# The last token tile finished and stored in column halves, with the last norm's coefficients made on ScalarE

**Profiler page.** One profiled execution on the slowest core, in us unless ns is written; L12 is line 12 of the kernel. 1 busy time (PEld: TensorE's weight loads), 2 busy tenths in 40 slices (PEclk: granted clock), 3 DMA queues, 4 the chain that ended last, 5 costly groups with the idle time before them and its releaser, 6 DMA issues.

```text
span 1000.7 us, 13435 instructions; the slowest of 8 cores (995.1 to 1000.7 us)
## 1 busy us (share of the span) xinstructions
PE 933.4 (93%) x4864; PEld 424.0 (42%) x4864; DVE 507.7 (51%) x878; ACT 322.7 (32%) x433; POOL 64.6 (6%) x105
## 2 busy tenths in 40 slices
PE   1688999999999999999969999999999999999993
PEld 1344444444444444444423444444444444444441
DVE  6677564533615447888866767604224334021221
ACT  2666642232232213555572232102103332311110
POOL 6001000000000010111110000001000000000000
PEclk9899999999999999999979999999999999999996
DMA  7745288495873298455558877903114442001111
GB/s 156 199 93 138 67 200 228 149 225 106 250 178 125 86 144 95 104 98 105 113 119 293 271 246 256 299 2 120 39 64 158 134 157 88 1 32 64 60 36 43
DMA packets 53266, 133.63 MB, mean 134 GB/s; under 512 B 21584, under 2 KB 22224, under 8 KB 51664
## 3 DMA queue, kind: packets, MB, share of 16 engines
q1 hardware_dynamic: 42816, 96.61, 31.7%
q0 software_dynamic: 10096, 36.01, 19.0%
q10 hardware_dynamic: 288, 0.14, 0.1%
HBM read 134.66 MB, written 12.58 MB: 147 GB/s over the span
## 4 chain that ended last, share of the span: by engine, by line
PE 72%; DVE 13%; DMA 8%; issue 3%; ACT 2%; SPq 0%; DVEq 0%; POOL 0%; ACTq 0%; POOLq 0%
PE PP L814 22%; PE PP L775 20%; PE PP L568 10%; PE PP L551 9%; DVE ST L1091 3%; DMA STG<-wfc 3%; DVE ST L1093 3%; PE PP L585 2%; DMA Y<-Z 2%; PE PP L604 2%; DMA scr_q<-MXC 2%; PE PP L611 1%; PE PP L791 1%; DVE ZT L1337 1%; DVE ZT L1334 1%
## 5 line engine op out<-in xcount | busy, mean ns | idle before, releaser
L775 PE MATMUL PP<-Y,WB 128*128 128x512 bf16 x1024 | 231.1, 384 | 8.3 <-ACT H L1029 6.5
L814 PE MATMUL PP<-WPJ,H 128*128 128x512 bf16 x896 | 197.8, 379 | 0.0
L775 PEld LDWEIGHTS PP<-Y,WB 128*128 128x128 bf16 x1024 | 98.6, 99 | 132.7 <-issue 21.9
L814 PEld LDWEIGHTS PP<-WPJ,H 128*128 128x128 bf16 x896 | 87.4, 98 | 106.3 <-issue 1.3
L1278 DVE TENSOR_SCALAR STG<-STG,QS 128x1024 f32<-128x1024 f32 x96 | 72.1, 751 | 99.2 <-PE PP L775 69.1
L1029 ACT ACTIVATE H<-PP,COLS,QS 128x1024 bf16<-128x1024 f32 x64 | 73.7, 1199 | 147.9 <-PE PP L791 147.9
L1091 DVE BATCH_NORM_STATS2 ST<-PP 128x6 f32<-128x512 f32 x32 | 22.1, 690 | 147.6 <-PE PP L822 147.4
L1249 DVE TENSOR_TENSOR U<-PP,U 128x512 bf16<-128x512 f32 x64 | 42.9, 691 | 102.9 <-ACT U L919 70.0
L1232 DVE TENSOR_REDUCE MXP<-STG 128x1 f32<-128x1024 f32 x64 | 75.7, 1212 | 18.1 <-DMA STG<-wfc 11.9
L911 ACT ACTIVATE V<-PP 128x512 bf16<-128x512 f32 x64 | 38.0, 595 | 96.0 <-PE PP L551 95.7
L919 ACT ACTIVATE U<-PP,COLS 128x512 bf16<-128x512 f32 x64 | 43.9, 686 | 62.6 <-PE PP L568 62.6
(11 more groups left out here) (148 smaller groups left out, 971.6 us busy)
## 6 DMA issues: line engine op xcount, KB each, us to landing
STG<-wfc SPq DMA_DIRECT2D x96, 512.0 KB, 4.9
STG<-wpj SPq DMA_DIRECT2D x64, 512.0 KB, 5.4
STG<-x SPq DMA_DIRECT2D x16, 512.0 KB, 10.3
out<-OUT POOLq DMA_DIRECT2D x16, 512.0 KB, 3.0
XB<-x POOLq DMA_DIRECT2D x16, 256.0 KB, 5.5
scr_x<-XB POOLq DMA_DIRECT2D x16, 256.0 KB, 5.5
X2T<-scr_x POOLq DMA_DIRECT2D x16, 256.0 KB, 3.9
WA<-wv POOLq DMA_DIRECT2D x2, 1024.0 KB, 14.1
```

The lines of the kernel that those rows point to most:

```text
L775: m = pe.matmul(ps[:, nh * 512:(nh + 1) * 512], WF[:, (o1 % 4) * 1024 + c * 128: (o1 % 4) * 1024 + (c + 1) * 128], y_at(h, c, nh * 512, 51 ...
L814: pe.matmul(ps[:, nh * 512:(nh + 1) * 512], H[:, f * 1024 + i * 128: f * 1024 + (i + 1) * 128], wpj_at(f)[:, nh * 512:(nh + 1) * 512], sta ...
```

**Starting point.**

| what | value |
|---|---|
| time, median of 3 runs | 1003.86 us (1003.79 to 1005.17) |
| the profiled execution: its own time | 1002.36 us |
| its span, on the slowest core (core 5) | 1000.7 us (cores 995.1 to 1000.7) |
| TensorE busy | 933.4 us (93%) |
| VectorE, ScalarE, GpSimd busy | 507.7, 322.7, 64.6 us |
| granted TensorE clock, mean of each core | 0.980 to 0.984 |
| PE, VectorE, ScalarE busy from 954.5 to 968.8 us (one tile of the last stage) | 14.30, 3.43, 1.41 us |

**Task.**

```python
x = x + _layernorm(_L0_attn_ref(_layernorm(x), ...))
x = x + _layernorm(_L0_ffn_ref(_layernorm(x), ...))

def _layernorm(x, axis=-1, eps=1e-5):
    m = jnp.mean(x, axis=axis, keepdims=True)
    v = jnp.var(x, axis=axis, keepdims=True)
    return (x - m) / jnp.sqrt(v + eps)

def _L0_ffn_ref(hidden_states, ...):       # 1024 -> 4096 -> 1024, 8-bit fake-quantised weights
    h = qat_lora_linear(hidden_states, W_fc, b_fc, A_fc, B_fc)
    h = jax.nn.gelu(h, approximate=False)
    return qat_lora_linear(h, W_proj, b_proj, A_proj, B_proj)
```

**Change tried.**

- The matmuls of token tile 15 (the last) go through all blocks for columns 0 to 511, raise `f2h_s`, and then do the same for columns 512 to 1023; their number stays the same. VectorE takes the statistics of the first half after `f2h_s`, of the second after `f2mm_s`.
- For all 16 tiles, the square root on ScalarE has the factor `QS2[:, 4:5]` (the square of `QS2[:, 3:4]`) folded into its input scale and gives `LA` outright; ScalarE then makes `LB` from `LA` and the negated mean `NM`, which VectorE makes before its reciprocal. The two VectorE operations that made `LA` and `LB`, and the hand-over back to ScalarE, are gone.
- For tile 15, output, addition and store are done by halves of 512 columns, and the two stores are issued by SyncE's queue; the other tiles are stored by GpSimd's queue as before.

```diff
...
     ot_s = [sm("out_stored0"), sm("out_stored1")]
+    otl_s = [sm("out_half0"), sm("out_half1")]
...
     f2mm_s = sm("ffn2_mm")
+    f2h_s = sm("ffn2_half")
...
     lnv_s = sm("ln_var")
-    lnb_s = sm("ln_coefs")
     zdone_s = sm("z_tile")
...
                              ).then_inc(stg_s[n % 4], 16)
+            for nh in range(2):
+                cols = slice(nh * 512, (nh + 1) * 512)
+                sp.wait_ge(out_s, NT + nh)
+                sp.dma_start(out=out_h[T - 128:T, cols],
+                             in_=OUT[:, 1024 + nh * 512:1536 + nh * 512]
+                             ).then_inc(otl_s[nh], 16)
+            sp.wait_ge(otl_s[0], 16)
+            sp.wait_ge(otl_s[1], 16)
...
             g.wait_ge(fmm_s, NF)
-            for t in range(NT + 2):
+            for t in range(NT + 1):
                 if t >= 2:
...
             g.wait_ge(ot_s[0], 16 * 8)
-            g.wait_ge(ot_s[1], 16 * 8)
+            g.wait_ge(ot_s[1], 16 * 7)
...
+            def ffn2_halves(ps, i):
+                for nh in range(2):
+                    cols = slice(nh * 512, (nh + 1) * 512)
+                    for f in range(NF):
+                        pe.matmul(ps[:, cols],
+                                  H[:, f * 1024 + i * 128:
+                                    f * 1024 + (i + 1) * 128],
+                                  wpj_at(f)[:, cols], start=f == 0,
+                                  stop=False)
+                    m = pe.matmul(ps[:, cols], T2P[:, i * 128:(i + 1) * 128],
+                                  BPJ[:, cols], start=False, stop=True)
+                    m.then_inc(f2mm_s if nh else f2h_s, 1)
             def ffn2_end(ps, i):
...
                     pe.wait_ge(ofin_s, 8 + i - 2)
+                if i == 7:
+                    ffn2_halves(ps, i)
+                    break
                 for f in range(NF):
...
                 a.wait_ge(lnv_s, LN_STEPS + t + 1)
-                a.activation(out=LA[:, o + 3:o + 4], in_=RV[:, o:o + 1],
-                             func=AF.Sqrt).then_inc(lns_s, 1)
-                a.wait_ge(lnb_s, t + 1)
+                a.activation(out=LA[:, o:o + 1], in_=RV[:, o:o + 1],
+                             func=AF.Sqrt, scale=QS2[:, 4:5]
+                             ).then_inc(lns_s, 1)
+                a.wait_ge(lns_s, LN_STEPS + t + 1)
+                a.activation(out=LB[:, o:o + 1], in_=NM[:, o:o + 1],
+                             func=ident, scale=LA[:, o:o + 1]
+                             ).then_inc(ab_s, k_ab.up())
+                a.wait_ge(ab_s, k_ab.n)
                 if t >= 2:
                     a.wait_ge(ot_s[t % 2], 16 * (t // 2))
-                a.activation(out=OUT[:, (t % 2) * 1024:(t % 2 + 1) * 1024],
-                             in_=ps[:, :], func=ident, bias=LB[:, o:o + 1],
-                             scale=LA[:, o:o + 1]).then_inc(ofin_s, 1)
+                for lo, n in ((0, 1024),) if t < NT - 1 else \
+                        ((0, 512), (512, 512)):
+                    at_o = (t % 2) * 1024 + lo
+                    a.activation(out=OUT[:, at_o:at_o + n],
+                                 in_=ps[:, lo:lo + n], func=ident,
+                                 bias=LB[:, o:o + 1], scale=LA[:, o:o + 1]
+                                 ).then_inc(ofin_s, 1)
...
             def final(t, ps):
                 o = (t % 2) * 4
                 mv = MV[:, (t % 2) * 8:(t % 2) * 8 + 2]
-                v.wait_ge(f2mm_s, t + 1)
-                stats(ps[:, 0:512], ps[:, 512:1024], 0, mv)
+                if t < NT - 1:
+                    v.wait_ge(f2mm_s, t + 1)
+                    stats(ps[:, 0:512], ps[:, 512:1024], 0, mv)
+                else:
+                    v.wait_ge(f2h_s, 1)
+                    v.bn_stats(out=ST6[:, 0:6], in_=ps[:, 0:512]
+                               ).then_inc(dv, k_dv.up())
+                    v.wait_ge(f2mm_s, NT)
+                    v.bn_stats(out=ST6[:, 6:12], in_=ps[:, 512:1024]
+                               ).then_inc(dv, k_dv.up())
+                    v.wait_ge(dv, k_dv.n)
+                    v.bn_aggr(out=mv, in_=ST6[:, 0:12]
+                              ).then_inc(dv, k_dv.up())
                 v.wait_ge(dv, k_dv.n)
...
                 ).then_inc(dv, k_dv.up())
+                v.tensor_single_scalar(out=NM[:, o:o + 1], in_=mv[:, 0:1],
+                                       scalar=-1.0, op=OP.mult
+                                       ).then_inc(dv, k_dv.up())
                 v.wait_ge(dv, k_dv.n)
...
                              ).then_inc(lnv_s, 1)
-                v.wait_ge(lns_s, LN_STEPS + t + 1)
-                v.tensor_tensor(out=LA[:, o:o + 1], in0=LA[:, o + 3:o + 4],
-                                in1=QS2[:, 3:4], op=OP.mult
-                                ).then_inc(dv, k_dv.up())
-                v.wait_ge(dv, k_dv.n)
-                v.scalar_tensor_tensor(
-                    out=LB[:, o:o + 1], in0=mv[:, 0:1], scalar=-1.0,
-                    in1=LA[:, o:o + 1], op0=OP.mult, op1=OP.mult
-                ).then_inc(lnb_s, 1)
             def final_add(t):
-                ou = OUT[:, (t % 2) * 1024:(t % 2 + 1) * 1024]
-                v.wait_ge(ofin_s, t + 1)
                 v.wait_ge(x2l_s[t % 2], 16 * (t // 2 + 1))
-                v.tensor_add(out=ou, in0=ou,
-                             in1=X2T[:, (t % 2) * 1024:(t % 2 + 1) * 1024]
-                             ).then_inc(out_s, 1)
+                for j, (lo, n) in enumerate(
+                        ((0, 1024),) if t < NT - 1 else
+                        ((0, 512), (512, 512))):
+                    at_o = (t % 2) * 1024 + lo
+                    v.wait_ge(ofin_s, t + 1 + j)
+                    v.tensor_add(out=OUT[:, at_o:at_o + n],
+                                 in0=OUT[:, at_o:at_o + n],
+                                 in1=X2T[:, at_o:at_o + n]
+                                 ).then_inc(out_s, 1)
...
```

**After the run.** New time over old: 0.9907, so faster.

The kernel takes 994.76 us (median; 993.99 to 1000.2) where the one before takes 1004.01 in the same comparison: the ratio is 0.9907, with an interval of 0.9878 to 0.9937, so 9.3 us less. The prediction was 1001.2 us, with 999.6 as its lower end: faster, as forecast, but by about three and a half times as much.

A forecast was written before the change was run, and what follows sets the result against it. TensorE sets the pace up to the last matmul, so only the tail can shrink: terms of 0.62, 0.45, 0.6 and about 0.9 sum to 2.6 us, 1003.86 to 1001.3; predicted 1001.2 us, between 999.6 and 1002.8.

The forecast's parts named there:

- The failing step: Behind the last store's landing, to the span's end at 1000.7 us: some 7.5 us without a row, left as it is.
- the 7.5 us belonged to GpSimd's queue: At the span's end: if the stretch is GpSimd's queue's, more is saved than forecast; no size or chance of its own.
- What the change acts on: Only the tail behind the last tile, 983.54 to about 993.2 us; new coefficients save nothing on tiles 0 to 14.
- The four terms: In the tail: first-half statistics 0.62, coefficients 0.45, output and addition by halves 0.6, store about 0.9; sum 2.6 us.
- statistics of the first half under the matmuls: In the tail, 983.54 to 984.16: the first half's statistics move under the matmuls, 0.62 us gone.
- coefficients, less the negated mean: Square root to output: two ScalarE operations replace 1.16 us, 0.55 gone, against some 0.1 for the negated mean; 0.45 net.
- output and addition by halves: Last tile: first half's addition runs beside second half's output, hiding half of the 1.22 us: 0.6 us.
- store on SyncE's queue: Addition's end to landing: SyncE issues at once, a half-size store lands in say 2.6 us instead of 3.6; about 0.9 gone.
- The strongest case against: SyncE's stores take 3.5 us or more, the 7.5 us take back half a microsecond: 1002.7; within 0.2% had chance 0.34.

**Why the prediction was right on the terms and wrong on the time.**

The main cause of the 9.3 us is the drain that ends GpSimd's program: 7.32 us that before the change began only when the last store, issued by GpSimd, had landed, and that now, with the last store on SyncE's queue, runs under the last tile's matmuls and statistics. From the last landing to the end of the span passed 7.62 us before and 0.29 after, so 7.33 of the 9.9 us by which the tail (from the last matmul to the end of the span) became shorter come from it; the other 2.6 are the prediction's own terms. With the last store alone moved to SyncE's queue, whole, the kernel took 996.9 us, ratio 0.9927 (0.9899 to 0.9955). With everything else of the change but the two half stores on GpSimd's queue it took 1003.0, ratio 0.9989 (0.9965 to 1.0014). And with the change complete, but GpSimd waiting for SyncE's stores before it ends, it took 1001.1, with the drain of 7.24 us again at the end.

**The failing step** is this one: the prediction said that "what follows up to the span's end at 1000.7 us, some 7.5 us, has no row; I leave it as it is". It had a row, and the change moved it away from the end. The timeline and the chain of waits stop at the last store's issue and list no DRAIN, but the source view of the line that opens the program block does: GpSimd, DRAIN, 7324 ns, start 993.2. A stretch of 7.5 us at the very end, three times the whole forecast gain, should have been traced to an engine before it was taken as constant. The prediction did add that more would be saved if the 7.5 us belonged to GpSimd's queue, which is what happened, but gave that case no place in its range (999.6 to 1002.8 us), and the measured 994.8 lies below it.

**What the change acts on** was right: only the tail behind the last matmul, no gain from the 15 other tiles, and as many matmuls as before. The last matmul ended at 980.8 us before and at 981.6 after (mean of the eight cores, one execution each; 980.3 to 981.5 in the three experiments named above), so no gain shows ahead of the tail.

**The four terms** came to 2.6 us, as forecast, with errors that cancel:

| term | forecast us | measured us | from |
|---|---|---|---|
| statistics of the first half under the matmuls | 0.62 | 0.60 | first statistics behind the matmuls to the aggregation, 983.54 to 984.94 before, 985.13 to 985.93 after |
| coefficients, less the negated mean | 0.45 | 0.27 | square root to output 1.16 before, 0.83 after; aggregation to reciprocal 0.64 before, 0.70 after |
| output and addition by halves | 0.6 | 0.36 | output's start to addition's end 2.60 before, 2.24 after |
| store on SyncE's queue | 0.9 | 1.4 | addition's end to landing 3.5 before, 2.1 after |

The aggregation and the reciprocal of the kernel before, on which the first two terms rest, are these lines of its timeline:

```profile
984.94 0.21 DVE L1096 BATCH_NORM_AGGREGATE MV<-ST 128x2 f32<-128x12 f32 x1
...
985.58 0.16 DVE L1362 RECIPROCAL RV<-VR 128x1 f32<-128x1 f32 x1
```

The coefficients saved less because ScalarE's operations with a per-partition scale took 0.29 us, not the 0.20 of the plain square root, and stood 0.38 and 0.45 us ahead of what follows them instead of 0.3. The Trainium skill has that (ScalarE: Activation LUTs, section What ACT_TABLE_LOAD costs): each per-partition pointer operand adds about 93 ns to an operation. The trace agrees, with 0.09 us between the two forms. Halving did hide half of the addition, as forecast: from the end of the output to the end of the addition passed 1.39 us before (988.20 to 989.59) and 0.79 after (989.17 to 989.96). What the forecast left out is that the two half outputs took 1.45 us together where the whole took 1.20, and that 0.25 us is what is missing. The store saved more: with the whole tile on SyncE's queue the way from the addition to the landing was 2.7 us, and by halves it was 2.1 for the second of them. The Trainium skill says the same of direction (DMA: Bandwidth & Descriptors, section Issuing engine by pattern: transfers issued by SyncE or ScalarE are generally faster than those of GpSimd); these runs agree, 2.7 against 3.5 us for the same 512 KB.

**The strongest case against** was that SyncE's stores would land no faster and the unexplained stretch would take something back. Neither happened: 2.1 us instead of 3.5, and the stretch shrank from 7.6 to 0.3.

**What to carry to other kernels.**

Look up how a program ends before you cost its tail: take the time from the last landing to the end of the span, and find the drain of each engine in the source view of the block's line. An engine whose drain is long should be released early, so its last store, and any wait for somebody else's, belongs on another queue, here SyncE's with a drain of 0.007 us. The 7.3 us saved there came off the way to the end on every core, while the two VectorE operations that each of the 15 other tiles lost show no gain at the last matmul.

**What the runs showed of the hardware that was not expected.**

GpSimd's drain grew with the number of transfers that GpSimd had issued in the whole program, not with their size or age: 7.242 and 7.247 us after 88 transfers, 7.324 after 89, 7.406 after 90, 9.947 after 121 (counted from the page's list of transfers by line and engine). Each of these is 0.0822 to 0.0824 us for each transfer, with next to nothing left over. The 32 added ones were of 256 bytes and long over, and counted as much as stores of 512 KB; two more waits on GpSimd, without a transfer, added nothing (7.242 us). It was the same on all eight cores. SyncE's drain shows no such growth: its queue had issued 197 or 198 transfers where it took 0.007 us at the end. Whether moving more of the early transfers off the queue shortens the drain in proportion was not tried.

GpSimd's last store began 0.58 us after the end of the addition that it waited for (989.59 to 990.17 in the kernel before), SyncE's 0.06 us after it (992.31 to 992.37 with the store alone moved).
